# Six maxima tiles moved into the first attention group, and its first row maxima turned and sent in another place

### Which function is being tuned?

```python
x = x + 0.5 * ffn(layernorm(x))      # NF4 weights, 512 -> 1792 -> 512
x = x + attention(layernorm(x))
x = x + 0.5 * ffn(layernorm(x))      # the same weights again

def attention(h):                    # h: 1 x 1024 x 512, 32 heads of 16
    q, k, v = split(h @ qkv_w + qkv_b)
    q, k = rope(q), rope(k)
    scores = (q @ k.T) * 16 ** -0.5 + causal_mask
    return (softmax(scores) @ v) @ out_w + out_b
```

### What was edited?

In `QKV_PLAN` the turn of group 0's first maxima goes behind the value projection of tile 5, and 18 maxima tiles of group 0 stand in the plan where 24 stood; the six others are dealt over the first three steps of group 0. ScalarE issues the four transfers of the first half's rows of group 0 itself, right after its copy, and SyncE no longer issues them.

```diff
-        QKV_PLAN += [("max_rows", 0, 0)]
-        for i in range(3):
-            QKV_PLAN += [("v", 5 + i)] + leading[15 + 3 * i:18 + 3 * i]
-        LED = 24
+        LED = 18
+        QKV_PLAN += [("v", 5), ("max_rows", 0, 0)] + leading[15:17] + [("v", 6)] + leading[17:LED] + [("v", 7)]
...
-            load_max_rows(0, 0)
...
                 act.activation(max_rows[half][:, :], ps[0:2 * GH, side_bank(item), :], ACT.Copy).then_inc(side_taken["act"], 1)
+                if g == 0 and half == 0:
+                    act.wait_ge(side_taken["act"], side_count(item))
+                    for j in range(GH):
+                        jj, a = j % 2, j // 2
+                        act.dma_start(stack_q[0][SLOT * jj + KA:SLOT * jj + KB, a, 0:HALF].bitcast(F32),
+                                      max_rows[0][2 * j:2 * j + 2, :].bitcast(F32)).then_inc(max_rows_in[0], 16)
```

### What does the profiler show before the change?

The page is one execution under the profiler, slowest core; times in us unless marked ns, Lnnn a source line. Parts: engine busy times, 40 slices in busy tenths (PEclk is TensorE's granted clock), DMA queues, the critical chain, the costliest instruction groups (busy, mean ns, idle before and its releaser), DMA issues.

```text
span 938.9 us, 13385 instructions
## 1 busy us (share of the span) xinstructions
PE 864.8 (92%) x4938; PEld 633.1 (67%) x4938; DVE 549.9 (59%) x896; ACT 428.9 (46%) x577; POOL 334.4 (36%) x340
## 2 busy tenths in 40 slices
PE   1799898999899899899999999998899999999997
PEld 1688786777688687554555455553577888888885
DVE  5878888876345868657888888882362111112232
ACT  6777777776323223224666666667321111111110
POOL 5787888889710557311342342112110000000000
PEclk9899999999999999858999999999899999999999
DMA  7423443444174235624531552300201322223555
GB/s 183 163 91 135 180 157 135 180 180 168 71 264 133 76 126 172 123 40 87 71 52 20 70 69 34 38 2 2 90 0 58 118 94 90 90 90 137 208 193 179
DMA packets 38539, 102.53 MB, mean 109 GB/s; under 512 B 12478, under 2 KB 16446, under 8 KB 31294
## 3 DMA queue, kind: packets, MB, share of 16 engines
q1 hardware_dynamic: 38476, 101.69, 37.0%
HBM read 68.63 MB, written 32.65 MB: 108 GB/s over the span
## 4 chain that ended last, share of the span: by engine, by line
PE 66%; DVE 15%; issue 6%; ACT 6%; POOL 5%; DMA 1%; SPq 0%; DVEq 0%; POOLq 0%; ACTq 0%
PE ps L1523 7%; PE ps L1304 7%; PE ps L1305 7%; PE ps L1306 7%; PE ps L1453 7%; PE ps L1322 4%; PE ps L1324 4%; PE ps L1323 4%; PE ps L1508 4%; DVE maxima L1149 4%; ACT lines L831 2%; PE ps L1470 2%; POOL w_scaled L686 2%; DVE ps L1020 2%; DVE ps L1016 2%
## 5 line engine op out<-in xcount | busy, mean ns | idle before, releaser
L1149 DVE TENSOR_REDUCE maxima<-ps 128x1 f32<-128x512 f32 (+3 forms) x320 | 186.0, 631 | 49.2 <-PE ps L1459 31.0
L947 ACT ACTIVATE probs<-ps 128x1024 f32<-128x1024 f32 (+1 forms) x192 | 149.3, 810 | 98.0 <-PE ps L1508 96.3
L1304 PE MATMUL ps<-xT_hi,wT 128*128 128x512 f32 x448 | 179.2, 400 | 12.0 <-DVE wT L1028 6.1
L1305 PE MATMUL ps<-xT_hi,wT 128*128 128x512 f32 x448 | 177.2, 396 | 0.0
L1306 PE MATMUL ps<-xT_lo,wT 128*128 128x512 f32 x448 | 177.1, 395 | 0.0
L1453 PE MATMUL ps<-stack_k,stack_q 48*128 48x512 f32 (+3 forms) x384 | 125.2, 412 | 3.0 <-DVE maxima L1149 1.1
L787 POOL TENSOR_SCALAR_AFFINE_SELECT probs<-probs 128x256 f32<-128x256 f32 x128 | 52.0, 407 | 207.7 <-ACT probs L947 205.1
L1036 DVE TENSOR_TENSOR hid<-silu_g,ps 128x512 f32<-128x512 f32 (+1 forms) x56 | 38.4, 685 | 137.2 <-PE ps L1306 136.4
L1304 PEld LDWEIGHTS ps<-xT_hi,wT 128*128 128x128 f32 x448 | 85.7, 191 | 32.4 <-DVE wT L1028 8.9
L1453 PEld LDWEIGHTS ps<-stack_k,stack_q 48*128 48x128 f32 x384 | 63.5, 194 | 61.8 <-DVE maxima L1149 53.2
L1508 PE MATMUL ps<-stack_q,stack_k 50*128 50x512 f32 (+3 forms) x384 | 99.9, 419 | 2.0 <-ACT probs L947 1.3
(11 more groups left out here) (116 smaller groups left out, 1401.0 us busy)
## 6 DMA issues: line engine op xcount, KB each, us to landing
wT<-weights_split SPq DMA_DIRECT2D x35, 1024.0 KB, 4.8
weights_split<-wT SPq DMA_DIRECT2D x21, 1024.0 KB, 3.8
stack_q<-qk_rows SPq DMA_DIRECT2D x42, 128.0 KB
stack_k<-qk_rows SPq DMA_DIRECT2D x42, 128.0 KB
qk_rows<-qk_hi SPq DMA_DIRECT2D x16, 256.0 KB, 2.0
qk_rows<-qk_lo SPq DMA_DIRECT2D x16, 256.0 KB, 2.5
codes<-in_L_ffn_gate_q SPq DMA_DIRECT2D x14, 256.0 KB, 3.0
codes<-in_L_ffn_up_q SPq DMA_DIRECT2D x14, 256.0 KB, 3.4
```

The lines of the kernel that those rows point to most:

```text
L947: act.activation(probs[step % 3][pair][:, :, c:HALF], ps[:, 2 * pair:2 * pair + 2, c:HALF], ACT.Exp, scale=float(D) ** -0.5).then_inc(exp_ ...
L1149: dve.tensor_reduce(maxima[:, c // BANK, st, heads[0]:heads[-1] + 1:2], ps[:, side_bank(item), 0:len(heads) * width].rearrange("p (j n) -> ...
L1304: pe.matmul(bank, w[0], xT_hi[:, kt, cols], start=kt == 0, stop=False)
L1305: pe.matmul(bank, w[1], xT_hi[:, kt, cols], start=False, stop=False)
```

### What were the times without the change?

| | before |
|---|---|
| time, median of 3 runs | 941.56 us (940.36 to 942.56) |
| profiled execution: time / span | 940.64 us / 938.9 us |
| TensorE busy | 864.8 us (92%) |
| VectorE / ScalarE / GpSimd busy | 549.9 / 428.9 / 334.4 us |
| mean granted TensorE clock | 0.965 |
| chain that ended last, by engine | PE 66%, DVE 15%, issue 6%, ACT 6%, POOL 5% |
| maxima tiles on DVE (L1149) | 320, 631 ns each |
| ScalarE: copy of the first `max_rows` | 382.15 us, 0.59 us |
| SyncE: first issue of the first half's rows | 385.68 us |
| SyncE: issue of one transfer of rows / transfer of the last rows, second half | 0.56 us / 1.66 us |

### What happened to the run time?

The kernel now needs 0.67% more time.

| | before | after |
|---|---|---|
| time, median of 20 executions each | 940.97 us (937.37 to 953.10) | 948.08 us (940.92 to 962.17) |
| ratio of times | | 1.0067, 95% interval 1.0036 to 1.0098 |
| profiled execution: time / span | 940.64 / 938.9 us | 941.16 / 939.4 us |
| TensorE / VectorE / ScalarE busy | 864.8 / 549.9 / 428.9 us | 865.6 / 549.8 / 428.8 us |
| chain that ended last | PE 66%, DVE 15% | PE 65%, DVE 15% |

The change made the kernel slower: by 0.7%, with an interval that lies wholly above 1.

The account below looks back on a forecast made before the run. It took a chain of TensorE and VectorE taking turns as the bound. First score 5.5 us sooner, 2.6 us given back, second half's turn 2.5 to 3 sooner: 941.56 less 2.8 is 938.8 us, between 935.8 and 941.8.

Parts of the forecast that it names:

- The gap and the turn: Before the first score: value projection (about 2.8 us) fills TensorE's 3.75 us gap, clock holds, turn takes half of 1.87 us.
- The first score 5.5 us sooner: End of the lead: first score near 389 instead of 394.61 us, rows there near 386.5, perhaps one or two us later.
- What is given back, put at 2.6 us: Group 0 after the first score: six more tiles at half clock, 0.43 us each; second half's turn 2.5 to 3 us sooner.
- The chain behind it is TensorE's and carries this to the end: From the second half's turn to the end: TensorE's chain keeps the gain, 941.56 less 2.8 is 938.8 us.
- strongest way to the other side: Group 0: VectorE-limited stretch and half clock start 5 us earlier, costing 4 to 5 us, ending near 943.5; slower 0.12.

Follow-up runs that it names:

- a near relative on the same chip: Only the six tiles moved, plus the turns of groups 1 to 7 five tiles later, against the kernel before: median 952.61 us, ratio 1.0093.

### Why was the prediction wrong?

The main cause of the measured loss (948.08 us where 938.8 was forecast, and 940.97 before) is TensorE's granted clock during the attention. In about half of the changed kernel's executions it falls to half once more there: in a traced execution of 961.79 us it was 0.50 from 434 to 492 us, where an execution of 941.16 us of the same kernel, much alike up to 437.5 us, had 1.00 again from 437.5 us. The span differs by 20.4 us. Ten of 20 executions of the changed kernel took over 951 us, at mean clocks of 0.951 or less; of the kernel before, 7 of 85 took over 948 us. The engines' work is the same.

Which part brings it: both parts of the new order do, the six tiles more than the turn. With only the six maxima tiles moved behind the lead all six executions took 953.6 us or more. With only the turn put behind the value projection two of twelve took over 948 us, but eight of twelve had a mean clock below 0.963, where 16 of 65 executions of before had, and its trace has a fall of over 13 us from 456.8 us. With both, and the rows left on SyncE, six of twelve took over 948 us. With only ScalarE's queue two of twelve did, both under 948.6 us, and no others had a mean clock below 0.963: the queue is not the cause.

Point by point:

- **The gap and the turn (right).** The prediction put the value projection into a pause of 3.75 us and expected the clock to hold. The pause became 0.83 us, the clock stayed at 1.00 and the turn took 1.03 instead of 1.87 us. With this part alone four of twelve executions took 936.4 to 937.9 us, though the median was 942.84 us.
- **The first score 5.5 us sooner (right in kind, somewhat less).** It came 4.73 us sooner in the execution of 941.16 us, counted from the same three tiles, and 4.03 and 3.72 us sooner in two others. The prediction had the rows there near 386.5 us, or one or two us later, and so ahead of the score. They were the last thing to arrive: the last transfer took 5.30 us from the start of its issue, not 1.66, and landed at 390.74 us, with the DMA engines full. Of the 1.33 us that TensorE stood, about 1.0 us is VectorE's taking of the last projection, which alone gave 0.99 us in the kernel with only the six tiles moved. Sending from ScalarE's queue helped little: with SyncE sending in the same order TensorE stood 2.54 us, and in two further executions of the changed kernel 2.04 and 2.33.
- **What is given back, put at 2.6 us (too small).** The turn of the second half's maxima in group 0 (at 409 us) came 1.41 us sooner behind the same three tiles, not 2.5 to 3, so 3.3 us went back; in the two other executions it came 0.56 and 0.39 us sooner, and 3.5 and 3.3 us went back. The term was six tiles at half clock; what it left out is that the half clock itself begins earlier: at 393.1 us instead of 398.2. With the turn alone moved, and the six tiles left in the lead, this turn came 4.33 us sooner; with the tiles moved beside it, and the rows sent by SyncE in both, it came 0.07 us later than before. The tiles had been computed between value projections at full clock and were put where TensorE runs at half.
- **"The chain behind it is TensorE's and carries this to the end" (the step that failed).** It treats the rest of the kernel as a fixed time. While the clock holds, it is nearly that: with the turn alone moved, 4.33 us of gain at the second half's turn were still 4.25 us at the first turn for group 2, 49 us later. But the clock does not hold as it did: there it fell 1.4 us later for over 13 us, and the gain was a loss of 1.15 us one group on. In the changed kernel's good executions 0.9 and 0.4 us of gain were left at the first turn for group 2 (82.74 and 83.23 instead of 83.63 us behind the three tiles), and in every second execution the clock took 10 to 20 us. The prediction's strongest way to the other side named the earlier fall to half clock, but ended it with the stretch of group 0 at 943.5 us; it did not think of falls that come later, and its range ended at 941.8.

What stands ahead of the falls: TensorE stands about 1.5 us ahead of the turn of the next group's first maxima, once in each of groups 1 to 4 (ahead of 457.7, 490.1, 522.6 and 555.0 us in an execution of 939.98 us of the changed kernel). In the order with only the six tiles moved the clock fell 1.5 and 0.2 us behind two such pauses, at 462.3 us for 6.8 and at 496.4 us for 20.5 us. Moving the turns five tiles away left pauses of 1.43 us and left the falls. Filling the pause with 1.4 us of repeated matmuls took the falls out of the trace from 437 to 658 us; the median went from 958.75 us to 949.35 us on another chip, and all six mean clocks lay higher (0.954 to 0.965 against 0.933 to 0.951), but against 0.947 to 0.958 for a near relative on the same chip they overlap. The Trainium skill, in "TensorE: Matmul & The Clock Gate", section "A second HAM failure mode: psum-queue depth-cycling", tells of a kernel that cycles through PSUM banks, idles for moments between groups of matmuls and so swings between the two clocks. The traces agree in part: falls stand behind pauses of 1.43 to 1.53 us at the side banks, but pauses of 1.53 and 1.54 us in the kernel before have none behind them.

What stays open: as the same pauses are followed by a clock of 1.00 in the trace of before, a pause alone does not bring a fall. What decides was not shown; that the new order shifts the decision is shown only by the counts. It is not the length of the first low stretch alone, as the execution of 939.98 us had 37.5 us of it at half clock, from 390 us, and no fall behind it. And the fall at 434 us, seen in two of three traces of the changed kernel, stands about 2 us behind a pause of only 0.31 us, which the kernel before has too (0.32 us) without a fall; the fill was not tried there, so for the changed kernel it is argued, not shown, that pauses in the attention are the trigger.

### What carries over to other kernels?

Filling a pause of TensorE at full clock gained more here than moving work away: 4.3 us at the second half's turn with the turn alone moved, 1.4 us or less once six tiles were moved as well out of a full-clock stretch into one at half clock. Where the profile shows a clock that falls and recovers, treat everything behind the change as able to change too: take many executions, look at their spread and mean clock, and read traces of both a good and a bad one. Count by mean clock and not by one limit of time, which hides falls in a kernel whose good executions have become faster. Undo the parts one at a time: here the turn alone had the fastest executions of all, and the tiles moved with it hid its gain, but its falls took the gain out of the median as well (942.84 us).

### What did the runs show of the hardware that was not expected?

- TensorE ran 54.5 us at half clock while busy all of the time by the profile (54.50 of 54.50 us). At half clock the matmuls left no pause, and still the clock did not come back before 492 us.
- Six repeated matmuls in each of seven groups, which change no result, cost 4.3 us in the traces (2.6 at half clock in group 0's attention, 1.7 behind it). Still the stretch with the last six of the seven was 9.4 us shorter than without them (194.36 against 203.71 us), as the clock held in the one trace and fell twice in the other.
- Of four small transfers of 4 KB each, issued from a queue of their own, the last took 5.30 us from the start of its issue while the 16 DMA engines were at a share of 1.04; at a share of 0.05 the last rows of the second half took 1.67 us (413.70 to 415.37 us). From SyncE's queue the last one was issued 3.2 us later, counted from the same three tiles, but took only 3.27 us and landed 1.2 us later (0.5 and 0.2 us later than in two further traces of the changed kernel).
